# Layer norms turned tile by tile, and the MLP's residual additions on GpSimd moved behind its norm

## The diff under test

The transposes wait for one tile at a time and go tile by tile, both halves of each, so that the first half's semaphore comes after the fifth transpose and not after the third. With `thirds` the last third follows, tile by tile, behind the first six. The number of fillers is an argument: 9 ahead of Mamba, 12 elsewhere. GpSimd's two additions in the routed block wait for the second norm's copies (`n2_done`) instead of for the merged `h`.

```diff
-def layer_norm(nc, owner, tag, ident, src, featT, after, x1=None, add_to=None, gb=None, twice=False, thirds=False):
+def layer_norm(nc, owner, tag, ident, src, featT, after, x1=None, add_to=None, gb=None, twice=False, thirds=False, fillers=12):
...
             wait_all(pe, after[TILES - 1] if isinstance(after, dict) else after)
-            warm_up(pe, ps_t[0], ident, 12)
-            pe.wait_ge(normed, TILES)
-            for h in range(parts):
-                if h == THIRDS - 1:
-                    pe.wait_ge(wrapped, TILES)
+            warm_up(pe, ps_t[0], ident, fillers)
+
+            def turn(h, t):
+                at = h * (TH if thirds else DH)
+                last = pe.transpose(ps_t[h][:, t * TP:(t + 1) * TP], x[:, t, at:at + wide], ident[0:TP, 0:TP])
+                if t == TILES - 1:
+                    last.then_inc(turned, 1)
+
+            for t in range(TILES):
+                pe.wait_ge(normed, t + 1)
+                for h in range(2):
+                    turn(h, t)
+            if thirds:
                 for t in range(TILES):
-                    at = h * (TH if thirds else DH)
-                    last = pe.transpose(ps_t[h][:, t * TP:(t + 1) * TP], x[:, t, at:at + wide], ident[0:TP, 0:TP])
-                last.then_inc(turned, 1)
+                    pe.wait_ge(wrapped, t + 1)
+                    turn(THIRDS - 1, t)
...
-        feat_done, base_done = layer_norm(nc, m, "mln", ident, R, featT, [], x1=x1, add_to=R, gb=weights["mln"], twice=True)
+        feat_done, base_done = layer_norm(nc, m, "mln", ident, R, featT, [], x1=x1, add_to=R, gb=weights["mln"], twice=True,
+                                          fillers=9)
...
             pool.wait_ge(*W.ready)
-            pool.wait_ge(merged, TILES)
+            wait_all(pool, n2_done)
             pool.tensor_tensor(R[:], R[:], h[:], ALU.add).then_inc(base, 1)
```

## The program it belongs to

```python
def _layernorm(x, axis=-1, eps=1e-05):
    m = jnp.mean(x, axis=axis, keepdims=True)
    v = jnp.var(x, axis=axis, keepdims=True)
    return (x - m) / jnp.sqrt(v + eps)
...
h = h + mamba_block(_layernorm(h))          # normalises its input again inside
h = h + routed_ffn(_layernorm(h))
h = h + rotary_attention(_layernorm(h))
h = h + experts(_layernorm(h))
...
# inside routed_ffn
normed = _ln(hidden_states, g1, b1)
...
h = hidden_states + merged
n2 = _ln(h, g2, b2)
ffn = jax.nn.gelu(n2 @ W1 + bf1, approximate=False) @ W2 + bf2
return h + ffn
```

## Baseline

| what | value |
|---|---|
| time, median of 3 runs | 340.59 us (338.22 to 341.88) |
| the profiled execution's own time | 337.37 us |
| its span, slowest core (core 3) | 336.1 us |
| spans of the 8 cores | 330.0 to 336.1 us |
| mean granted clock of the cores | 0.944 to 0.964 |
| PE busy | 284.8 us (85%) |
| DVE busy | 242.8 us (72%) |
| ACT busy | 156.9 us (47%) |
| POOL busy | 133.3 us (40%) |

### Its profile

The page is one execution under the profiler, slowest core; times in us unless marked ns, Lnnn a source line. Parts: engine busy times, 40 slices in busy tenths (PEclk is TensorE's granted clock), DMA queues, the critical chain, the costliest instruction groups (busy, mean ns, idle before and its releaser), DMA issues. The chain is left out here.

```text
span 336.1 us, 4378 instructions; the slowest of 8 cores (330.0 to 336.1 us)
## 1 busy us (share of the span) xinstructions
PE 284.8 (85%) x1541; PEld 198.9 (59%) x1541; DVE 242.8 (72%) x393; ACT 156.9 (47%) x307; POOL 133.3 (40%) x91
## 2 busy tenths in 40 slices
PE   8896999999789887897666659699979899698797
PEld 7453668687666652453222225577859667586466
DVE  0867999991343698979999996589830588538873
ACT  2858995800056495473455451545033225055230
POOL 0000347640020799996999960263220071001100
PEclk9979799999997699578999999999979999799999
DMA  7944961000002899958699100000000000000000
GB/s 145 189 116 106 241 158 36 26 26 8 0 0 34 138 150 200 237 94 211 199 201 272 45 0 0 2 0 3 2 1 0 0 0 4 0 2 1 0 2 26
DMA packets 19151, 24.16 MB, mean 72 GB/s; under 512 B 4580, under 2 KB 17105, under 8 KB 19034
## 3 DMA queue, kind: packets, MB, share of 16 engines
q1 hardware_dynamic: 19130, 23.89, 31.6%
HBM read 23.55 MB, written 0.33 MB: 71 GB/s over the span
## 5 line engine op out<-in xcount | busy, mean ns | idle before, releaser
L1185 POOL TENSOR_TENSOR mb_bu<-mb_du,mb_b_row 128x864 f32<-128x864 f32 x31 | 62.2, 2033 | 3.9 <-DVE mb_hs L1234 2.4
L1002 PE MATMUL mb_ps_y<-mb_prod,ident 128*128 128x512 f32 (+1 forms) x88 | 39.7, 576 | 22.5 <-DVE mb_prod L1242 22.5
L431 PE MATMUL tok_ring<-tok_wts,tok_stem_pt 120*96 120x288 f32 (+1 forms) x160 | 43.7, 428 | 3.9 <-DVE tok_wts L679 3.7
L1002 PEld LDWEIGHTS mb_ps_y<-mb_prod,ident 128*128 128x128 f32 x88 | 16.0, 198 | 44.7 <-DVE mb_prod L1242 32.5
L1234 DVE TENSOR_TENSOR_SCAN mb_hs<-mb_hs,mb_bu 128x864 f32<-128x864 f32 x21 | 40.9, 1949 | 1.3 <-ACT mb_hs L1115 1.3
L598 POOL TENSOR_TENSOR tok_wts<-tok_wts,tok_coords_b 96x576 f32<-96x576 f32 x7 | 22.0, 3141 | 49.3 <-DVE tok_wts L673 49.3
L431 PEld LDWEIGHTS tok_ring<-tok_wts,tok_stem_pt 120*96 120x96 f32 (+1 forms) x160 | 26.4, 171 | 18.3 <-issue 5.2
L1115 ACT ACTIVATE mb_hs<-mb_free,mb_a_neg 128x288 f32<-128x288 f32 x48 | 20.2, 474 | 21.6 <-DVE mb_prod L1242 18.6
L1115 ACT ACTIVATE mb_hs<-mb_delta,mb_a_neg 128x288 f32<-128x288 f32 x45 | 20.2, 493 | 11.5 <-DVE mb_prod L1242 9.7
L547 ACT ACTIVATE tok_wts<-tok_coords_b,tok_pix_xy 120x576 f32<-120x576 f32 x35 | 24.9, 781 | 0.0
L1242 DVE TENSOR_TENSOR mb_prod<-mb_hs,mb_c_row 128x864 f32<-128x864 f32 x22 | 23.3, 1058 | 1.6 <-DVE mb_hs L1234 0.9
(11 more groups left out here) (344 smaller groups left out, 552.2 us busy)
## 6 DMA issues: line engine op xcount, KB each, us to landing
mb_b_row<-bc_scratch SPq DMA_DIRECT2D x32, 144.0 KB, 8.1
mb_c_row<-bc_scratch SPq DMA_DIRECT2D x32, 144.0 KB, 7.3
tok_coords_b<-offset_scratch SPq DMA_DIRECT2D x7, 540.0 KB, 10.0
w_exp_w<-in_e_w SPq DMA_DIRECT2D x6, 384.0 KB
tok_w_dcn<-in_dcn_w SPq DMA_DIRECT2D x1, 1152.0 KB, 10.7
w_mlp_w<-in_ffn_w SPq DMA_DIRECT2D x2, 576.0 KB
tok_patches<-in_patches SPq DMA_DIRECT2D x6, 168.0 KB, 4.5
w_inp_w<-in_in_w SPq DMA_DIRECT2D x1, 576.0 KB
```

The costliest lines, as they stand in the source:

```text
L431: return pe.matmul(ps_smp[n % 2][h][:, 0:HALF_SMP], stem_pt[0:rows, n, k, :], wts[n % HAT_RING][0:rows, k, h * HALF_SMP:(h + 1) * HALF_SMP ...
L1002: last = pe.matmul(ps_y[:, at_cols], ident[:], flat(x)[:, at_cols], start=n == 0, stop=n == UNITS - 1)
L1185: pool.tensor_tensor(bu[n % RING][:], du[d][:], b_row[n % ROW_RING][:].unsqueeze(1).to_broadcast([P, DT, TOK]), ALU.mult).then_inc(bu_done, 1)
```

## On the chip

The edit saved 1.4% of the run time.

The kernel after takes 332.81 us in the median of 4 runs (331.92 to 338.39), the kernel before 341.0 us on the same occasions. Run against run the ratio is 0.9856, with a 95% interval of 0.9812 to 0.99: faster by 1.4%. The ratio leaves disturbed runs out and takes after at 332.5 us and so before at 337.4 us (332.5 over 0.9856), which is the time of its profiled execution, so it shows less than the medians, which lie 2.4% apart. 1.4% of 340.6 us is 4.9 us, against 2.4 us that were forecast.

The account below looks back on a forecast made before the run. It took the changed parts as an engine-to-engine chain where savings reach the end: 1.2 + 0.45 + 0.25 + 0.25 - 0.2, about 2.0 us, plus 0.4 for the clock, giving 338.2 us (335.6 to 340.8 in 8 cases of 10).

Parts of the forecast that it names:

- The direct terms: Savings in the norms' chain: 1.2 + 0.45 + 0.25 + 0.25 - 0.2, about 2.0 us.
- GpSimd out of VectorE's way: Routed block's second norm: with the additions behind the copies, three normalising operations fall from 2.15 to 0.95 us, saving 1.2 us.
- Turning by tile in the routed block's norms: Both norms of the routed block: fillers end just before the last tile, so tile-by-tile transposes save about 0.25 us each.
- Ahead of Mamba, 0.45 us: Norm ahead of Mamba: nine fillers end before the first tile is ready, so tile-by-tile transposes save the full 0.45 us.
- Rotary attention 0: Norm ahead of the rotary attention: fillers end as the last tile does, so nothing is gained.
- experts' norm +0.2 us: Norm ahead of the experts: the first copy now waits for five transposes, charged at 0.2 us.
- the mis-sized term: MLP clock: a shorter TensorE gap may keep full speed, about 1.5 us on a core with the drop; 0.4 us added.
- The rival that was named: Fewer fillers or shifted stages bring 3 us clock drops into two other stages, 1.5 us each, ending at 341.9 us.

## Afterwards

### Why the prediction was right in direction and half the size

The change makes the kernel faster by 1.4%, about 4.9 us. The main cause in the traces is TensorE's clock, which stands at full speed for longer in stages whose work is the same: about 2.5 of the 5.2 us by which the mean core became shorter. The shorter chain in the norms, which the prediction put first, gives about 1.75 us. Part of the clock's share is luck: it hangs on where the stages happen to stand, as shown below.

**The direct terms held in their sum, in part by errors that cancel.** The prediction summed them to 2.0 us; the traces of the kernels before and after give 1.75 us.

- *GpSimd out of VectorE's way, 1.2 us forecast.* With the additions behind the copies, the three normalising operations take 0.95 us on every core. Before, they took 2.15 us on seven of 16 cores, the slowest of the trace among them, and 1.66 us on nine: 0.93 us more than after in the mean, so the forecast was too high there. The variance's operation got shorter too, 0.17 us after for 0.54 before, which the prediction had overlooked. In the stretches around that norm this is 0.37 and 0.90 us, 1.27 in all, and moving the additions alone gave the same two numbers. Timeline of core 3 before, and after in the last line:

```profile
242.67 0.54 DVE L758 TENSOR_SCALAR fln_var<-fln_mv 96x3 f32<-96x3 f32 x1
245.89 0.70 PE L816 MATMUL fln_ps_t<-ident,fln_x 96*96 96x96 f32 x6 [1.34 <-DVE fln_x L766]
239.69 0.17 DVE L758 TENSOR_SCALAR fln_var<-fln_mv 96x3 f32<-96x3 f32 x1
```

  What slows down ends with GpSimd's operation. On core 3 before, the first addition ends at 243.19 us and the variance's operation at 243.21; the second addition ends at 244.66 us, and the first normalising operation, which had started at 243.69, ends at 244.92 after 1.23 us. The second one, behind the addition, takes 0.36 us. The third takes 0.71 us on the seven slow cores, beside GpSimd's memsets, and 0.37 us on the other nine. The Trainium skill (GPSIMD Engine Reference, Specifications) says that GpSimd's SBUF interfaces are shared with VectorE, with contention for VectorE instructions in a two-port mode or with two SBUF inputs. The trace agrees with contention for some instructions only: beside the same addition of 1.40 us the three statistics operations took 0.86 us, as in the other norms, and only the operations with scalars slowed down, from 0.37 to as much as 1.23 us. That these run in a two-port mode no run here shows.
- *Turning by tile in the routed block's norms, 0.25 us each.* The first gave 0.33 us. The second gave nothing of its own once GpSimd was out of the way: its six transposes start at 241.41 us, behind the last normalised tile at 241.28, since the twelve fillers last until then. That is the case the prediction had seen ahead of the rotary attention, and had missed here, where it reckoned with fillers that end earlier than the last tile.
- *Ahead of Mamba, 0.45 us.* From the first normalising operation to the first product of the input projection took 2.5 us before and 2.17 us after on cores at full clock: 0.32. On cores at half clock there it took 3.86 us before and 2.9 to 3.2 after: the fillers themselves end late, and with nine of them instead of twelve and nothing else changed it was 3.0 to 3.2 us too. The prediction had no term for that.
- *Rotary attention 0, experts' norm +0.2 us.* Both right: 2.32 and 2.33 us; 2.08 us before and 2.25 after on cores at full clock. Timeline of core 3, the experts' norm and the first product behind it, before and then after:

```profile
295.56 0.95 DVE L766 TENSOR_SCALAR eln_x<-R,eln_mv,eln_r 96x192 f32<-96x192 f32 x3
297.64 1.70 PE L1985 MATMUL exp_ps<-exp_feat,w_exp_ws 64*96 64x288 f32 x12
287.65 0.95 DVE L766 TENSOR_SCALAR eln_x<-R,eln_mv,eln_r 96x192 f32<-96x192 f32 x3
289.90 1.70 PE L1993 MATMUL exp_ps<-exp_feat,w_exp_ws 64*96 64x288 f32 x12 [0.26 <-ACT exp_feat L794]
```

**The clock was the mis-sized term: 0.4 us allowed, about 2.5 us measured on the mean core.** That is 0.9 us in Mamba, 0.4 in the MLP and 1.6 ahead of the experts, less 0.4 in the experts' own stage. With the direct 1.75 us, 1.1 us that two executions differ by in the scans, and 0.2 us lost ahead of Mamba it makes up the 5.2. The prediction had priced one of the places. The mean granted clocks over more executions give the same order of size: that of a core was 0.950 and 0.954 before (80 and 96 core spans, on two chips) and 0.958 after (24). Taking the missing share of each span as lost, an estimate from these numbers, that is 16.8 and 15.2 us before and 14.0 after: 1.2 to 2.8 us.

- *In the MLP.* Four of 16 traced cores of the kernel before fell to 1.2 GHz there for 3.4 us and lost 1.7 us each; none of 24 did in the three kernels with the additions moved. The mechanism fits the forecast: a gap of 1.34 us on TensorE between the fillers and the transposes. The average over cores is 0.42 us, so this place alone is what the prediction allowed. The number varies between executions, three of eight in one trace of before and one in the other, and five of eight with nine fillers alone. With turning by tile and the additions left in place, two of 24 cores fell, and there transposes break up the gap. Two parts of the change thus remove the same loss, and their gains do not add.
- *In Mamba's gate products.* The prediction named three fillers fewer as a danger to the clock; they were a gain. In all kernels with nine fillers 16 of 24 cores kept 2.4 GHz in these products, in all kernels with twelve none of 48. From 104 to 108 us core 0 of before shows a granted clock of 0.63, core 0 of after 1.00:

```profile
104.00:108.00 4.00, 4.00 (x12) 2.90 (x11) 1.46 (x5) 3.55 (x11) 0.20 (x1) 0.63 0.57 83
```

```profile
104.00:108.00 4.00, 4.00 (x19) 3.17 (x20) 0.64 (x2) 3.96 (x11) 0.00 (x0) 1.00 0.29 76
```

  On the cores that keep the clock the gate's copy comes 5.1 us behind the first product of delta, on the others of all kernels 6.7 to 8.0, and about 0.9 us of that reaches the first scan on the mean core. With nothing but nine fillers in place of twelve, where the transposes start no earlier, five of eight cores kept the clock and the kernel took 0.9882 of before (0.9827 to 0.9936). So it is the number of fillers and not the earlier transposes; but only 0.6 us of that kernel's time stands in this stage, and its ratio does not measure the effect. The other condition is where the clock's last fall stood. Of the 24 cores with nine fillers, 13 had a fall that started 1.0 to 1.2 us ahead of Mamba's first normalising operation and three had one 3.1 to 3.3 us behind it: all 16 kept the clock. The other eight had a fall 2.3 to 2.5 us ahead of it, or none there, and all lost it 13.3 to 14.8 us behind it. With twelve fillers a fall 1.0 to 1.3 us ahead did not help: the next one came at 15.8 to 16.1 us. Why fewer products ahead keep the clock up 13 us later is open.
- *Ahead of the experts.* This is the largest piece, 1.44 us on the mean core in spite of the norm's +0.17 us. Ten of 16 cores before (three in one trace, seven in the other) stood at 1.2 GHz for 10.2 us and needed 35 us from the rotary projection to the experts' first product; at full clock it is 30.6 us. After the change none of 8 did, and in the five kernels with only one or two of its parts, and nothing added, four of 40. No part changes that stage but for its norm. What they share is that they bring the stage forward. Over the 72 cores of nine traces the outcome goes with one number, the time from the rotary norm's first normalising operation to the fall of the clock: at 25.8 to 26.2 us it stays low for 10.2 us (17 of 18 cores), at 26.3 to 27.1 us mostly for 3.4 us (22 of 24), at 27.3 to 27.9 us for 6.8 us (all 12), and 18 cores had no fall. The same holds in every kernel. Three fillers added in the block's first norm to the kernel that only turns by tile, which make the stage 0.54 us later, brought three cores of eight back to 35 us and left none under 32 us; with the turning alone it had been one core at 35 and three under 31. The mean core lost 1.1 us. That was a test with a smaller shift than planned, on another chip, and it brought back three cores and not the four or more that I had expected: the dependence on time is shown by the offsets, its share of the gain is less firm. This piece is luck as far as the change goes: nothing in the edit aims at it, and the shift of 0.54 us took part of it back. The Trainium skill (TensorE: Matmul & The Clock Gate, What's actually happening) says that the clock's observation is free-running and "doesn't reset when your kernel starts". The offsets agree with it: where the stage happens to stand against those times decides the loss.

The kernel's time is that of its slowest core of eight, and each core draws these losses for itself. Fewer and shorter falls cut the tail: 10 of 80 core spans of the kernel before, in ten runs on one chip, were 340 us or more (2 of 96 on another chip), none of 24 of the kernel after. Nor were any of 152 of the four kernels with a part of the change that ran on the first chip.

**What stays open.** Between the first scan and the next norm the mean core was 1.1 us faster after. The kernel that moves only the additions, the same code as before up to there, showed the same 1.1 us, so this is spread between executions and no effect of the change. The ratios do not share the gain out among the parts. The additions moved alone gave 0.9851, the whole change without them 0.9875, the whole change with twelve fillers 0.9847, and nine fillers alone 0.9882, all on one chip, with intervals that overlap each other and that of the whole change; turning by tile alone gave 0.9965 on another chip. On the first chip these four kernels have a mean core of 331.7 to 332.2 us against 335.4 of before: each of these edits came with 3.2 to 3.7 us there. That fits gains that come from the clock and do not add, but a share that belongs to the chip or the occasion is not ruled out. And the experts' stage ran 0.4 us slower on the mean core, which has a cause of its own, below.

**The rival that was named,** clock falls of 1.5 us each in two more stages and an end at 341.9 us, did not come. The prediction gave a change within 1% the largest chance, 0.66, since it priced the clock in one stage and on the slowest core of one trace. The trace of before holds a spread of 4.5 us among its cores ahead of the experts.

### What to carry to other kernels

Average a trace by stage over all cores before pricing a small change: steps of equal size between cores of one kernel (1.7 and 4.5 us here) were clock falls, and they can outweigh the microseconds of the chain. Gains that cure the same idle gap do not add, and fillers are to be tried in smaller numbers too, each time with the clock of the stages behind them in view. Move GpSimd's work on SBUF beside a stretch in which VectorE is idle, which was worth 1.27 us here. Let transposes go by tile where the fillers end before the last tile: that gave 0.3 us in two norms, nothing where they ended with it, and cost 0.17 us where the first copy had to wait for five transposes.

### What the runs showed of the hardware that was not expected

A third level of the granted clock, 0.8125, appeared in the experts' stage in five of nine traces, for 15 us on some cores. Busy time by stretch, core 2 and then core 0 of after:

```profile
303.00:317.00 14.00, 11.28 (x69) 7.19 (x69) 9.65 (x28) 4.29 (x10) 1.58 (x2) 0.81 0.00 1
```

```profile
303.00:317.00 14.00, 11.44 (x85) 8.05 (x87) 10.69 (x29) 4.16 (x11) 1.59 (x2) 1.00 0.00 1
```

Core 2 needed 39.9 us for that stage, core 0 38.5. The level was uneven within a die: it stood for 15.1 us on cores 2 and 3 of after and not at all on cores 0 and 1. What brings it on was not tried. All four kernels that ran on one chip show it, whatever part of the change they had, and none of the three traces taken on two other chips does; so the 0.4 us may belong to the chip and not to the change (for the traces of before and after the chip is not on record). And a loss of clock is paid in one place for what TensorE did in another: three fillers more or less at 90 us went with half or full clock in the products at 105 us, on 16 of 24 cores.
